# Relative-position attention: the scratch rows of the shift stored in chunks with a pitch of 10,304 bytes

## The diff under test

The scratch tensor gets 129 chunks of 2,576 elements (10,304 bytes, 161 times 64). Partition p stores its 2,052 raw elements at the start of chunk p + 1: elements 0 to 1,023 with the first half, the others with the second. Before, the partitions' elements lay without gaps, 8,208 bytes apart. As a reader's 2,048 elements run over the end of its chunk by up to 508 elements, partition p also writes its first elements a second time, behind the elements of chunk p: partitions 0 to 63 write 512 of them (2 KB each), partitions 64 to 127 write 256 (1 KB each). These are two more DMAs for each unit, issued between the first half's store and the first read. Partition p's read starts 2,572 elements (10,288 bytes) after that of p - 1; before it was 2,048 elements. The semaphore of a unit's stores counts to 64 where it counted to 32.

```diff
--- before.py
+++ after.py
@@ -20,6 +20,8 @@
 FT = F // P
 UNITS = B * H
 ROW = S + 1
+CHUNK = 2576
+FIRST = 1024
 RING = 4
 GROUP = 4
 GROUPS = H // GROUP
@@ -156,7 +158,7 @@
         q_dram = nc.dram_tensor("q_split", [B, H, 4 * HD, S], F32).ap()
         k_dram = nc.dram_tensor("k_split", [B, H, HD, 2, S], F32).ap()
         p_dram = nc.dram_tensor("p_split", [H, HD, 2, S], F32).ap()
-        raw_dram = [nc.dram_tensor(f"raw_{i}", [S * ROW], F32).ap() for i in range(RING)]
+        raw_dram = [nc.dram_tensor(f"raw_{i}", [P + 1, CHUNK], F32).ap() for i in range(RING)]
 
 
 
@@ -412,16 +414,23 @@
                             if t == 0 and n >= RING:
                                 sp.wait_ge(shifted_read[slot], (turn(b, k, 0) + 1) * 32 - 32)
                             sp.wait_ge(raw_copied, n * T + (t + 2))
-                            sp.dma_start(raw_dram[slot].rearrange("(p t m) -> p t m", p=P, m=ROW)[:, t:t + 2, :],
-                                         raw[:, k % 2, t:t + 2, :]).then_inc(raw_written[slot], 16)
+                            flat = raw[:, k % 2, :, :].rearrange("p t m -> p (t m)")
+                            part = slice(0, FIRST) if t == 0 else slice(FIRST, T * ROW)
+                            sp.dma_start(raw_dram[slot][1:P + 1, part], flat[:, part]).then_inc(raw_written[slot], 16)
+                            if t == 0:
+                                for first, width in ((0, S), (P // 2, S // 2)):
+                                    rows = slice(first, first + P // 2)
+                                    sp.dma_start(raw_dram[slot][rows, T * ROW:T * ROW + width], flat[rows, 0:width]
+                                                 ).then_inc(raw_written[slot], 16)
                         if m is not None:
                             slot = (k - LAG_READ) % RING
                             if t == 0:
-                                sp.wait_ge(raw_written[slot], turn(b, k, LAG_READ) * 32 + 32)
+                                sp.wait_ge(raw_written[slot], turn(b, k, LAG_READ) * 64 + 64)
                                 if m >= RING:
                                     sp.wait_ge(turned, (m - (RING - 1)) * T)
                             sp.dma_start(score[:, slot, t:t + 2, :],
-                                         raw_dram[slot][S:S + S * S].rearrange("(p t m) -> p t m", p=P, m=S)[:, t:t + 2, :]
+                                         raw_dram[slot].rearrange("p c -> (p c)")[CHUNK + S:CHUNK + S + P * (CHUNK - T)]
+                                         .rearrange("(p c) -> p c", p=P)[:, 0:T * S].rearrange("p (t m) -> p t m", m=S)[:, t:t + 2, :]
                                          ).then_inc(shifted_read[slot], 16)
 
                     if has_units(b):
@@ -598,7 +607,7 @@
                 if n is None:
                     return
                 if it == 0 and not (isinstance(n, int) and n < 2):
-                    act.wait_ge(raw_written[(k - 2) % RING], turn(b, k, 2) * 32 + 32)
+                    act.wait_ge(raw_written[(k - 2) % RING], turn(b, k, 2) * 64 + 64)
                 act.wait_ge(raw_done, n * T + (it + 1))
                 nc.scalar.activation(raw[:, k % 2, it, 1:ROW], act_ps[it][:], ACT.Copy).then_inc(raw_copied, 1)
```

## What the kernel has to compute

```python
def _relative_shift(emb):
    b, h, l1, l2 = emb.shape
    padded = jnp.concatenate([jnp.zeros((b, h, l1, 1), emb.dtype), emb], axis=-1)
    padded = padded.reshape(b, h, l2 + 1, l1)
    return padded[:, :, 1:, :].reshape(b, h, l1, l2)
...
AC = jnp.einsum('bihd,bjhd->bhij', q + u, k)
BD = jnp.einsum('bihd,jhd->bhij', q + v, p)
BD = _relative_shift(BD)
attn = jax.nn.softmax((AC + BD) / math.sqrt(d), axis=-1)
out = jnp.einsum('bhij,bjhd->bihd', attn, val).reshape(b, s, d)
out = out @ Wf + bf
```

## Baseline

| what | value |
|---|---|
| time, median of 3 runs | 989.0 us (986.62 to 989.45) |
| time of the profiled execution, its span | 984.15 us, 982.4 us |
| busy: PE, VectorE, ScalarE | 84%, 74%, 67% of the span |
| DMA: packets, bytes | 107,459, 316.63 MB |
| HBM read, written | 165.88 MB, 149.68 MB |
| SyncE's queue, share of 16 engines' span | 91.4% |
| chain that ended last | PE 42%, DMA 13%, VectorE 12%, ScalarE 10% |

### Profiler output for the unedited kernel

One profiled execution on the slowest core, in us unless ns is written; L12 is line 12 of the kernel. 1 busy time (PEld: TensorE's weight loads), 2 busy tenths in 40 slices (PEclk: granted clock), 3 DMA queues, 4 the chain that ended last, 5 costly groups with the idle time before them and its releaser, 6 DMA issues.

```text
span 982.4 us, 15786 instructions
## 1 busy us (share of the span) xinstructions
PE 824.5 (84%) x4844; PEld 525.4 (53%) x4844; DVE 728.8 (74%) x2101; ACT 656.7 (67%) x1167; POOL 131.5 (13%) x355
## 2 busy tenths in 40 slices
PE   2479878988889988988888988888899888899867
PEld 0255555555565555655555555655556555556525
DVE  5267666977877878787868779787878778678854
ACT  3357666776866777666866678577777767656553
POOL 5101000230121101230112101220102301101000
PEclk9979999999999999999999999999999999999998
DMA  6799999999998999899998999899998999999600
GB/s 126 248 383 356 373 360 372 356 339 366 362 375 316 334 375 372 311 347 369 357 342 284 345 391 370 307 332 370 374 364 296 353 367 327 364 311 334 243 0 22
DMA packets 107459, 316.63 MB, mean 322 GB/s; under 512 B 17776, under 2 KB 19440, under 8 KB 107376
## 3 DMA queue, kind: packets, MB, share of 16 engines
q1 hardware_dynamic: 104400, 314.96, 91.4%
q10 hardware_dynamic: 2976, 0.66, 0.3%
HBM read 165.88 MB, written 149.68 MB: 321 GB/s over the span
## 4 chain that ended last, share of the span: by engine, by line
PE 42%; DMA 13%; DVE 12%; ACT 10%; SPq 4%; issue 4%; POOL 1%; DVEq 0%; ACTq 0%
PE act_ps L1134 12%; DMA q_rows<-q_split 12%; PE pv_ps L1152 7%; PE ac_ps L1118 7%; PE act_ps L1106 6%; ACT raw L603 4%; PE aux_ps L1037 3%; DVE score L814 3%; ACT prob_t L611 2%; PE aux_ps L1025 2%; DVE stats L721 2%; DVE score L804 2%; SPq L415 1%; ACT hid L640 1%; PE aux_ps L1051 1%
## 5 line engine op out<-in xcount | busy, mean ns | idle before, releaser
L611 ACT ACTIVATE prob_t<-act_ps 128x512 f32<-128x512 f32 x512 | 286.2, 606 | 145.5 <-PE act_ps L1134 138.7
L603 ACT ACTIVATE raw<-act_ps 128x512 f32<-128x512 f32 x512 | 270.4, 607 | 134.7 <-PE act_ps L1106 132.4
L804 DVE CUSTOM_DVE_ANT_0 score<-ac_ps,score 128x512 f32<-128x512 f32 x512 | 340.1, 682 | 11.1 <-DMA score<-raw 11.1
L814 DVE TENSOR_SCALAR score<-score,row_max 128x512 f32<-128x512 f32 x512 | 247.7, 502 | 127.8 <-PE ac_ps L1118 82.7
L1134 PE MATMUL act_ps<-ident,score 128*128 128x128 f32 x2048 | 297.9, 279 | 40.9 <-DVE score L814 35.4
L1134 PEld LDWEIGHTS act_ps<-ident,score 128*128 128x128 f32 x2048 | 241.9, 143 | 145.5 <-issue 71.3
L1118 PE MATMUL ac_ps<-k_rows,q_rows 128*128 128x512 f32 x512 | 239.8, 494 | 20.1 <-DVE row_max L804 18.3
L1106 PE MATMUL act_ps<-pos_rows,q_rows 128*128 128x512 f32 x512 | 165.4, 428 | 47.0 <-DMA q_rows<-q_split 46.6
L1106 PEld LDWEIGHTS act_ps<-pos_rows,q_rows 128*128 128x128 f32 x512 | 92.3, 195 | 125.7 <-DMA q_rows<-q_split 56.7
L1152 PE MATMUL pv_ps<-prob_t,v_cols 128*32 128x512 f32 x1024 | 139.3, 618 | 3.9 <-ACT prob_t L611 3.9
L1118 PEld LDWEIGHTS ac_ps<-k_rows,q_rows 128*128 128x128 f32 x512 | 94.7, 193 | 58.6 <-DVE row_max L804 44.8
(11 more groups left out here) (117 smaller groups left out, 553.9 us busy)
## 6 DMA issues: line engine op xcount, KB each, us to landing
raw<-raw SPq DMA_DIRECT2D x256, 513.0 KB, 6.6
score<-raw SPq DMA_DIRECT2D x256, 512.0 KB, 7.3
q_rows<-q_split SPq DMA_DIRECT2D x128, 128.0 KB, 6.8
q_split<-split SPq DMA_DIRECT2D x32, 256.0 KB, 4.9
k_rows<-k_split SPq DMA_DIRECT2D x256, 32.0 KB, 6.0
k_split<-split SPq DMA_DIRECT2D x16, 256.0 KB, 5.3
x_prep<-L_attn_x SPq DMA_DIRECT2D x9, 256.0 KB, 5.7
x_post<-L_attn_x SPq DMA_DIRECT2D x7, 256.0 KB, 5.5
```

The source lines that it names most:

```text
L603: nc.scalar.activation(raw[:, k % 2, it, 1:ROW], act_ps[it][:], ACT.Copy).then_inc(raw_copied, 1)
L611: nc.scalar.activation(prob_t[:, prob_slot((k - LAG_EXP) % H), jt, :], act_ps[jt][:], ACT.Exp, scale=SCALE).then_inc(exp_done, 1)
L804: nc.vector.tensor_tensor_reduce(out=s, in0=ac_ps[it % 2][:], in1=s, scale=1.0, scalar=LOWEST, op0=ALU.add, op1=ALU.max, accum_out=row_max ...
L814: nc.vector.tensor_scalar(s, s, row_max[:, c:c + 1], None, ALU.subtract).then_inc(shifted_max, 1)
```

## Measured

Slower: a run takes 6.3% more time than it did.

The changed kernel takes 1050.79 us (1046.51 to 1052.31, 4 runs) against 987.81 us (984.48 to 989.45, 4 runs): ratio 1.0627, 95% interval 1.0584 to 1.0670, 63 us more by the medians. The profiled execution's span went from 982.4 to 1048.1 us.

The account below looks back on a forecast made before the run. The prediction took the DMA engines, full at 350 GB/s, as the bound: 72 - 27 + 11 = 56 us more DMA work, 60% of it showing, 34 us, gave 1022 us, 8 in 10 between 962 and 1062; slower 0.60.

Parts of the forecast that it names:

- Step 1: From 60 to 920 us the DMA engines are full (0.99 at 350 GB/s); the added 25.2 MB cost 72 us.
- Step 2: Raw writes, now on 64-byte boundaries, give back 7%, 27 us; reads, now mostly off them, take 3%, 11 us.
- Step 3: PE's waits for the queries' DMA, 27 times and 46.6 us together, grow with the DMA queue.
- Step 4: Of 56 us more DMA work, 60% shows at the kernel's end, 34 us, as compute sets some pace too.
- The way to the other side: In mixed traffic unaligned writes hold engines at 350 GB/s; aligned, near 395, the kernel ends near 955 us; faster 0.33.

## Looking back

### Why the prediction had the range but not the reason

The prediction said slower, 1022 us, 962 to 1062; measured were 1050.79 us. The direction and the range held, by luck: 34 us more were forecast, 63 came, and they came from a term that the sum did not have, SyncE's time to issue, put at nothing.

**The main cause of the outcome** is the issuing of the second writes, not what they carry. SyncE issues all transfers of the loop in one order; the second writes add two instructions to each unit, 686 ns each by the median, 190 us in all in the trace, between ScalarE's copy and the first read, the second store, the queries and the keys. From that copy until the next queries are issued it took 5.64 us in place of 4.40, for every two units, while the queries landed as fast as before, counted from the end of their issue (6.12 us, was 6.31). With the second writes left out and the new pitch kept, the kernel took 982.59 us, as before. With both issues kept and each piece cut to 64 bytes, it took 1047.96 us, as in full. With the two made one over all 128 partitions, which moves 8.4 MB more, it took 1034.86 us, though there the queries' landing grew too, to 6.88 us. Moved behind the loads of queries and keys, bytes and number unchanged, they gave 1018.48 us, with 50.9 us of new waits of ScalarE for stores to land. TensorE's lower clock, 0.95 in place of 0.99 of full speed from 60 to 920 us, comes with the waits; its share of the 63 us was not separated.

**Step 1: the DMA engines have no time left, so 25.2 MB cost 72 us.** This step failed. The packet time was well sized: the packets of 1 and 2 KB took some 70 us more of the 16 engines' time than before. But it did not become the kernel's time. The step took a DMA share of 0.99 at 350 GB/s for a limit. With the pieces cut to 64 bytes the share still read 0.97 at 327 GB/s, and the time stayed: the bytes were worth 3 us of 63 there, and 8 us with the queries' load moved to the head of a step. The landings bear this out: the reads took 7.3 us to land before and 6.6 after. The 215.5 us that SyncE waited for ScalarE's copies before were read only as a sign that compute sets some of the pace; they were the issuer's room, of which the change used up 96 us.

**Step 2: aligned stores give back 27 us, unaligned reads take 11.** With the second writes left out the net of both was nothing, ratio 0.9988 (0.9951 to 1.0025). The reading behind it was sound: the first stores, alone and unaligned, ran at 402 GB/s, and in both traces the median packet of 4 KB takes 159 or 160 ns, aligned or not. In the presence of the second writes the old layout took 1063.60 us against 1050.79, but there they went to memory of their own; what makes that difference stays open (the queries' landing was longer there, 6.47 us against 6.12).

**Step 3: the queries' waits grow.** Right: 46.6 to 90.7 us, from 27 waits to 43. But they grew through later issues, not through a longer queue: the queries' transfer landed 6.6 us after its issue began, 6.8 before. Nor are they a cause by themselves. With the queries' load at the head of each step they all but vanish, in the kernel before (954.66 us) as in the changed one (1014.95 us), and the second writes still cost 60 us: then VectorE waits 123.3 us for the shifted rows, whose reads stand behind the same two issues.

**Step 4: 60% of the DMA work shows.** As the work was the wrong quantity, its share means nothing. SyncE's books show where the time went: its issue time rose by 176.4 us, its waits for ScalarE's copies fell from 243.2 to 126.5 us, and the difference of 60 us is close to the span's 65.7. That is a balance and shows no cause; the runs above do.

**The way to the other side**, that unaligned stores hold the engines at 350 GB/s, is excluded by the 982.59 us with aligned stores and no second writes, where the engines still moved 350 GB/s.

The Trainium skill, Perfetto Trace Analysis, section "DMA Instruction — HWDGE (DVE, Sync)", says that the time of a DMA instruction in the profile is the sequencer's, from its wait for the descriptor generator until the descriptors are made and the semaphore is pushed, and that the moving of the data is not in it. The runs agree in that the bytes hardly matter to it: 64 pieces of 64 bytes cost SyncE 734 ns and 64 of 1 or 2 KB 686 ns. The Trainium skill, DMA: Bandwidth & Descriptors, section "Rules for kernel authors", advises one transfer over 128 partitions in place of two over halves; here one took 433 ns to issue against 2 x 686, and the kernel was 16 us faster with it, with more bytes.

That SyncE's issue time is the price, and not something else that comes with two more DMAs, rests on the order and the number of issues in these runs and on the times from copy to issue; issuing the second writes from another engine was not tried.

### What to carry to other kernels

Add up the issue instructions of the engine that issues the transfers, and look at what stands between the event that it waits for and the load that the next round needs; a transfer added there can cost time even if it carries almost nothing: two of 4 KB for each unit cost as much here as 128 and 64 KB did. A DMA share near 1 shows that packets are in flight, not that bytes are the limit (0.97 at 327 GB/s in one of these kernels, 1.02 at 366 in another): see whether landings grow. Here, moving the queries' load to the head of a step gave 3.2% to the kernel before, without a byte saved.

### What the runs showed of the hardware

How long SyncE took for an issue went by its place behind ScalarE's copy more than by what it carried. The first issue of a step took 338 or 339 ns in the median, in the kernel before, in the changed one and in the one with a single second write over all partitions. The third took 713 ns before (a store of 128 pieces of 4 KB), 895 in the changed kernel (64 pieces of 1 KB) and 762 with the single second write (a read). So the 686 ns of the second writes is the median of two places, 476 ns for the first of a pair and 895 for the other.

The size of the pieces made no difference: cut to 64 bytes, the pair took 477 and 898 ns. Nor were 64 pieces cheaper than 128: in the same second place of a step, 476 ns for 64 of 2 KB against 434 for 128 of 2 KB. What makes the third issue long was not looked into.
